# Reordering the first stage of a decoder layer: x_proj behind two z chunks, alpha rows between the halves of the out projection

### What does this kernel compute?

```python
def _L0_attn_ref(x, ...):          # the first stage, on _layernorm(x)
    xz = jnp.einsum('btd,ed->bte', x, in_proj_w)
    x_inner, z = jnp.split(xz, 2, axis=-1)
    ...                            # causal depthwise convolution with 4 taps
    x_conv = jax.nn.silu(jnp.transpose(xc, (0, 2, 1)))
    x_ssm = jnp.einsum('btd,ed->bte', x_conv, x_proj_w)
    B_ssm, C_ssm = jnp.split(x_ssm, 2, axis=-1)
    dt = jax.nn.softplus(jnp.einsum('btn,dn->btd', B_ssm, dt_proj_w) + dt_proj_b)
    alpha = jax.nn.sigmoid(jnp.mean(dt, axis=-1, keepdims=True))
    def step(h, inp):
        a, xt = inp
        h = a * h + (1.0 - a) * xt
        return (h, h)
    ...                            # scan over the 128 tokens of a sequence
    y = y * D_param + x_conv
    y = y * jax.nn.silu(z)
    return jnp.einsum('btd,ed->bte', y, out_proj_w)
x = x + _L0_attn_ref(_layernorm(x, axis=-1), ...)
x = x + _L0_xattn_ref(_layernorm(x, axis=-1), ctx_512, ctx_512, ...)
x = x + _L0_ffn_ref(_layernorm(x, axis=-1), ...)
```

### What does the change do?

Only the order inside the engines' programs changes; no operation is added or taken away. `out_proj` gets a half as an argument.

```diff
-            def out_proj(g):
+            def out_proj(g, half):
                 pe.wait_ge(S["a_gated"], KI * g + KI)
-                for j in range(GB):
+                for j in range(half * GB // 2, (half + 1) * GB // 2):
...
                 if has_prev:
-                    out_proj(g - 1)
+                    out_proj(g - 1, 0)
                 if not has_next:
                     pe.wait_ge(S["b_prep_copied"], 1)
                 alpha_rows(g)
+                if has_prev:
+                    out_proj(g - 1, 1)
                 if has_next:
+                    z_part(g + 1, 1 - par, (0, 1))
                     x_proj(g + 1, 1 - par)
-                    z_part(g + 1, 1 - par, (0, 1))
                     if has_after:
                         transpose_xn(g + 2)
                     z_part(g + 1, 1 - par, (2, 3))
...
             def step_a(g, par, has_next=True, has_after=True):      # ScalarE
                 softplus_abs(g)
                 nc.scalar.preload_act_table_set("natural_log_exp_and_others")
+                softplus_exp(g, range(GB))
                 if has_next:
-                    first_tap(g + 1, (0,))
-                softplus_exp(g, (0, 1))
-                if has_next:
-                    first_tap(g + 1, (1,))
+                    first_tap(g + 1, (0, 1))
                 else:
                     copy_prep()
-                softplus_exp(g, (2, 3))
+                softplus_ln(g, range(GB))
+                exp_alpha(g)
                 if has_next:
-                    first_tap(g + 1, (2,))
-                softplus_ln(g, (0, 1))
-                if has_next:
-                    first_tap(g + 1, (3,))
-                softplus_ln(g, (2, 3))
-                exp_alpha(g)
-                if has_after:
-                    xn_rows(g + 2)
-                if has_next:
-                    silu_x(g + 1, 1 - par)
+                    first_tap(g + 1, (2, 3))
                 else:
                     normalise(0)
                 copy_alpha(g)
                 if has_next:
+                    silu_x(g + 1, 1 - par)
+                    silu_z(g + 1, 1 - par, (0, 1))
+                    if has_after:
+                        xn_rows(g + 2)
                     copy_b(g + 1)
-                    silu_z(g + 1, 1 - par, (0, 1))
                     if has_after:
                         copy_xnT(g + 2, par)
                     silu_z(g + 1, 1 - par, (2, 3))
...
                 relu_sums(g)                                        # VectorE
+                if has_next:
+                    conv(g + 1, (0, 1), (1,))
                 if has_after:
                     xn_bias(g + 2)
...
                 if has_next:
-                    conv(g + 1, (0, 1))
-                    conv(g + 1, (2, 3), (1, 2))
+                    conv(g + 1, (0, 1), (2, 3))
                 softplus_sums(g)
+                alphas(g)
                 if has_next:
-                    conv(g + 1, (2, 3), (3,))
-                alphas(g)
+                    conv(g + 1, (2, 3))
                 if has_prev:
                     resid(g - 1)
                 recurrence(g, par, has_next, has_after)
```

More of the change, by code:

```diff
@@ L713, in _ @@
             q_part(1)
-            out_proj(G - 1)
+            out_proj(G - 1, 0)
+            out_proj(G - 1, 1)
             pe.wait_ge(S["b_stage_copied"], 1)
```

### Where does the old version spend its time?

The page is one execution under the profiler, slowest core; times in us unless marked ns, Lnnn a source line. Parts: engine busy times, 40 slices in busy tenths (PEclk is TensorE's granted clock), DMA queues, the critical chain, the costliest instruction groups (busy, mean ns, idle before and its releaser), DMA issues. The chain is left out here.

```text
span 689.4 us, 13603 instructions
## 1 busy us (share of the span) xinstructions
PE 619.5 (90%) x4050; PEld 549.9 (80%) x4050; DVE 533.5 (77%) x1170; ACT 481.9 (70%) x887; POOL 267.5 (39%) x314
## 2 busy tenths in 40 slices
PE   4859798897989798999996999999999999999992
PEld 3647585766758575889875999999999999999992
DVE  3768797977978965786654657999998998988992
ACT  3797685868758742486752035988989889898881
POOL 2004040322403425465664141444564554554621
PEclk7989998989989886997985789999999999999997
DMA  9400000000000000579898321212122121211200
GB/s 293 135 1 1 0 1 0 0 0 0 1 0 1 0 1 15 169 240 293 276 306 269 111 93 31 63 52 62 53 63 61 53 58 52 68 50 56 66 23 0
DMA packets 34452, 52.06 MB, mean 76 GB/s; under 512 B 2383, under 2 KB 24272, under 8 KB 34292
## 3 DMA queue, kind: packets, MB, share of 16 engines
q1 hardware_dynamic: 29156, 36.19, 16.4%
q0 software_dynamic: 4992, 14.43, 7.0%
q10 hardware_dynamic: 272, 1.05, 0.4%
HBM read 39.07 MB, written 13.50 MB: 76 GB/s over the span
## 5 line engine op out<-in xcount | busy, mean ns | idle before, releaser
L776 PE MATMUL bank<-slot_xT,x_flat 128*128 128x128 f32 x1248 | 145.7, 275 | 1.3 <-DVE slot_xT L1424 1.3
L776 PEld LDWEIGHTS bank<-slot_xT,x_flat 128*128 128x128 f32 x1248 | 142.5, 192 | 1.6 <-issue 1.6
L370 POOL TENSOR_TENSOR yv<-yv,gz 128x512 f32<-128x512 f32 x32 | 53.0, 1665 | 162.4 <-DVE yv L1138 162.4
L1444 DVE TENSOR_TENSOR w_lo<-w_sb,w_hi 128x1024 fp32r<-128x1024 f32 x78 | 95.1, 1220 | 7.3 <-ACT w_hi L1048 7.2
L788 PE MATMUL bank<-w_hi,hT_hi 128*128 128x256 f32 x312 | 91.4, 293 | 2.1 <-DVE slot_o L1451 2.1
L1029 ACT ACTIVATE x_flat<-w_sb 128x2048 f32 x39 | 74.0, 1900 | 24.4 <-DVE idx L1406 24.4
L789 PE MATMUL bank<-w_lo,hT_hi 128*128 128x256 f32 x312 | 88.0, 282 | 0.0
L790 PE MATMUL bank<-w_hi,hT_lo 128*128 128x256 f32 x312 | 87.9, 282 | 0.0
L1048 ACT ACTIVATE w_hi<-w_sb 128x1024 fp32r x78 | 81.2, 1043 | 1.4 <-PE bank L790 1.4
L455 POOL DMA_INDIRECT x_flat<-token_rows,gather_cols x39 | 38.9, 997 | 99.1 <-DVE slot_o L1455 95.8
L465 POOL DMA_INDIRECT layer_out<-slot_o,scatter_cols x39 | 56.4, 1446 | 34.3 <-POOL scatter_cols L462 33.5
(11 more groups left out here) (169 smaller groups left out, 1312.1 us busy)
## 6 DMA issues: line engine op xcount, KB each, us to landing
w_sb<-in_w_t SPq DMA_DIRECT2D x16, 1024.0 KB, 8.8
token_rows<-arena SPq DMA_DIRECT2D x8, 1024.0 KB, 5.3
x_flat<-in_x SPq DMA_DIRECT2D x1, 3072.0 KB, 16.1
arena<-in_ctx_t SPq DMA_DIRECT2D x8, 256.0 KB, 6.0
arena<-in_ctx SPq DMA_DIRECT2D x8, 256.0 KB, 5.5
uu<-in_in_w_t ACTq DMA_DIRECT2D x1, 1024.0 KB, 7.0
x_flat<-in_x SPq DMA_DIRECT2D x2, 512.0 KB, 7.1
x_flat<-in_b SPq DMA_DIRECT2D x1, 1024.0 KB, 4.9
```

What stands on the lines that cost most here:

```text
L370: nc.gpsimd.tensor_tensor(yv[:, c, :], yv[:, c, :], gz[par][:, c, :], ALU.mult) \
L776: mm = matmul(bank[2 + 2 * par + half][:, f * P:(f + 1) * P], w1_now[par][:, k * F + at:k * F + at + P], xT_d[:, k, :], start=(k == 0), st ...
L1444: v.tensor_tensor(w2_lo[:, fs, :], split(w2_sb[:, bass.ds(e * (KF * D) + half * 4 * D, 4 * D)], 4), w2_hi[:, fs, :], ALU.subtract).then_in ...
```

### How fast was the old version?

| what | value |
|---|---|
| measured, median of 3 runs | 686.34 us (686.08 to 686.51) |
| the profiled execution's own time | 691.46 us |
| span of its profile | 689.4 us |
| TensorE matmul busy, whole span | 619.5 us (90%) |
| VectorE busy, whole span | 533.5 us (77%) |
| ScalarE busy, whole span | 481.9 us (70%) |
| stretch 139.50 to 169.20 us, one step: TensorE / VectorE / ScalarE busy | 26.70 / 24.52 / 20.69 us |
| granted TensorE clock in that stretch | 0.90 of full speed |

### Did it help?

The edit saved 3.1% of the run time.

The changed kernel took 665.70 us (663.88 to 667.63, 4 runs) beside 686.42 us (686.08 to 690.57, 4 runs) for the kernel before: a ratio of 0.9685, 95% interval 0.9639 to 0.9731. That is 3.1% faster. The forecast was 676.8 us in 672.5 to 682.5; the gain is about twice the one forecast. The profiled execution of the changed kernel is its fastest (663.88 us) and that of the kernel before is above its median (691.46 us), so the two spans differ by 27.6 us, 7 us more than the medians do. Therefore only the first stage is compared by its rows.

The account below looks back on a forecast made before the run. The prediction took a first-stage step of about 30 us as a ring of waits through ScalarE, VectorE and TensorE, no engine filling it. Seven steps, each 1.4 us shorter, give 9.8 us: 676.8 us, range 672.5 to 682.5.

Parts of the forecast that it names:

- the order would make the first stage shorter by freeing VectorE's idle time: First stage: six taps fill VectorE's old idle time, 3.5 us ahead of the recurrence; faster by over 0.2% given 0.88.
- the recurrence would begin 2.1 us earlier: VectorE, first stage: the recurrence, begun just behind alpha's copy at 171.84 us, begins about 2.1 us earlier, of 3.5 us idle.
- not 2 us: Softplus sum behind six taps instead of ten: alpha's exponential, at 165.49 us, was to come about 2 us earlier.
- most of this would be given back: B copy's remainder on VectorE placed at 175.8 us against 176.48 us: only 0.7 us earlier, with new idle time of 1.3 us.
- x_proj's 4.2 us: TensorE: x_proj, taken as 4.2 us with its waits, runs behind two z chunks ahead of the B copy.
- the 2.6 us of the sum: TensorE: the two z chunks now ahead of x_proj were taken as 2.6 us.
- 1.4 us a step and 9.8 us in all: First stage: a step shorter by about 1.4 us; seven steps with a next group give 9.8 us.
- The 1 us that the transposed rows were to save: Behind the B remainder, the second transposed block no longer waits (1 us); dt_proj comes about 1.3 us earlier.
- The last step gained nothing, as forecast: Last step of the first stage: no gain, as its residual still waits for the whole out projection.
- The danger named: TensorE's clock falls between the halves, slowing second half and z chunks: some 2 us more a step, about 691 us; slower 0.08.
- the 2.5 us feared: TensorE between the halves of the out projection: a wait of about 2.5 us for alpha.

### Why was the prediction right in its direction and wrong in its size?

**The cause.** A step of the first stage is VectorE's work, 24.6 us, plus what it waits for: 4.7 us in a step of 29.3 us before, 1.1 us in a step of 25.9 us after. Two chains cause these waits. One goes from the softplus sum over alpha to the recurrence; the other from the x silus over x_proj and the transposes to the remainders of B and of the transposed rows, which stand inside the recurrence. Both hang on ScalarE's program behind alpha's exponential, and so on the softplus sum. Putting that sum behind six taps instead of ten starts both earlier. With this part alone the kernel took 675.6 us beside 689.8 us (ratio 0.979, 0.972 to 0.986); with everything else of the change but not this part it took 705.3 us beside 690.8 us (ratio 1.025, 1.019 to 1.031). This is the main cause, a half to two thirds of the gain by itself: the seven steps that have a next group took 203.8 us before, 193.6 us with this part alone and 182.8 us with the whole change. The rest of the change takes the ratio on to 0.969 only where alpha is early: the alpha copy ahead of the table load and the silus, and the normalised rows behind them. That order alone made the kernel slower, 699.0 us beside 690.8 us: the wait ahead of the recurrence fell from 3.5 to 0.6 us, but VectorE then waited 2.1 us for the B remainder and 2.0 us for the transposed rows.

**That the order would make the first stage shorter by freeing VectorE's idle time: right.** The wait of 3.5 us ahead of the recurrence is gone.

**That the recurrence would begin 2.1 us earlier: the first step that failed, on the low side.** From the step's statistics it begins at 12.9 us instead of 16.8 us, 3.9 us earlier. The softplus sum itself moved by 3.6 us (10.2 to 6.6 us), not 2 us: the ten taps took 6.6 us and the six take 4.1 us, 2.5 us less, and the wait for GpSimd's power, 1.1 us ahead of the taps, also went, because two taps now stand in front of it. This wait stands in the trace of the kernel before, but the prediction's sum gave it no term. The second half of the out projection ended at 152.4 us, while the taps ran to 152.1 us, so the residual behind them did not hold the recurrence.

**That most of this would be given back, the B remainder coming only 0.7 us earlier behind a new wait of 1.3 us: the second step that failed.** It came 3.4 us earlier, behind a wait of 0.5 us. The prediction took x_proj's 4.2 us over as a property of the operation. It was a property of its place: in the kernel before it ran at a granted clock of 0.5 to 0.6 while its silus were still coming, in the changed one at 1.0 with its silus done, and there it took 1.94 us. With dummy matmuls to hold the clock and the silus still coming it took 2.63 us, so of the 2.25 us between 4.19 and 1.94 us about 1.6 us are the clock and 0.7 us the silus. The two z chunks ahead of it took 3.0 us, not the 2.6 us of the sum, which took 0.4 us of this back. The Trainium skill, page "TensorE: Matmul & The Clock Gate", Part 1, names 1.2 and 2.4 GHz as the two levels; the trace agrees, with a granted clock of 0.50 in the window in which x_proj's eight matmuls took 4.19 us and of 1.00 in the one in which they took 1.94 us.

**But the clock is not what bound the kernel before.** With dummy matmuls in TensorE's waits x_proj fell to 2.63 us there and the kernel to 688.4 us beside 689.8 us, no difference that can be measured; the low clock held up the transposed rows in three of the seven steps, by 2.0 us together. It mattered for the prediction's sum, where x_proj behind two z chunks was to set the B remainder. What the changed kernel would take with x_proj at the low clock was not measured.

**That the change gives 1.4 us a step and 9.8 us in all: too small by half.** The changed steps are 3.4 to 4.4 us shorter in the middle of the stage, and the seven steps together 21.0 us, about the difference of the medians (20.7 us). The 3.4 us are the 3.9 us by which the recurrence begins earlier less the new wait of 0.5 us. The 1 us that the transposed rows were to save was there in one step only; over the seven steps it was 2.0 us. The forecast of 676.8 us itself stands 0.3 us above what its own terms give (686.3 less 9.8 is 676.5 us). The last step gained nothing, as forecast: its residual waited 2.8 us for the out projection before and 3.7 us after.

**The danger named, TensorE's clock falling between the halves of the out projection: not here, but real.** TensorE waits 1.2 us for alpha there, not the 2.5 us feared, and keeps its clock. With the softplus part of the change undone and the halves kept, it waited 5.8 us, the second half took 5.3 us instead of 3.6 us, and the kernel took 705.3 us.

**What moving x_proj brought: nothing.** With x_proj ahead of the z chunks again, and ScalarE's order fitted to it, the kernel took 663.4 us. With alpha's rows behind the whole out projection again it took 669.9 us, which the intervals hardly tell from the changed kernel's 665.7 us; its seven steps were 3.1 us longer. ScalarE's new order together with the early softplus, but with TensorE's order wholly as before, was not run, so how the rest of the gain, 10.8 us in the seven steps, divides between ScalarE's order and the halves stays open; the 3.1 us are what the halves are worth once all else is in place.

### What carries over to other kernels?

In a pipeline of in-order engines, write a step as the work of one engine plus each of its waits, and follow every wait to the chain that ends in it. Take the engine that is fullest once waits and a low clock are gone: here VectorE, with 24.6 and 24.8 us of work, and not TensorE, whose busy time shrank from 25.8 to 23.9 us. Count the waits in several steps, as they differ from step to step. And an order that shortens one chain and lengthens another moves the wait and can cost 1.4%, as here. A reduction whose result starts several chains belongs as early in the program of the engine that ends them as its inputs allow, and its small waits on a third engine can be covered with work that is ready. Before a matmul's time is moved to a new place in a sum, read the granted clock in its window: its time there may be half.

### What did the runs show of the hardware that was not expected?

The low clock needed no long single wait. In the step from 155.07 us of the kernel before TensorE was idle for 1.9 us, busy 1.2 us with alpha's rows, idle for 1.6 us, and then x_proj ran at a granted clock of 0.60; in the step ahead of it, after 2.0 and 1.6 us of idle time, at 0.50. In the changed kernel one idle time of 1.2 us between busy stretches left it at 1.00 from 146.6 to 157.1 us.

The steps of one kernel differ by the clock's state: the kernel before had steps of 30.27 and 29.27 us one behind the other with the same work. In the longer one x_proj ran at 0.50, the first z chunk behind it at the low clock too (0.50 from 143.8 to 145.3 us; the two chunks took 3.8 us, in the next step 3.0 us), and VectorE waited another 1.0 us for the transposed rows. With the clock held by dummy matmuls the four steps in the middle were 29.24 to 29.30 us.

A table load of ScalarE took 1.28 us, and the silu behind it began at its end (149.63 us, 1.28 us, next at 150.92 us). The Trainium skill, page "ScalarE: Activation LUTs", section "What ACT_TABLE_LOAD costs", adds a drain of about 1.38 us to each switch; here no such time stands between the load and the activation behind it, and the 0.02 us between the alpha copy's end and the load leaves none ahead of it either, so the measurement decides for 1.28 us.
